# A second pass whose transposes write in another order, and a fifth slot for its rows

### What is the reference?

```python
# first layer
e = concatenate([u, i])                  # x, each part through a small matrix
h = adj @ (adj.T @ e)
x1 = layernorm(x + layernorm_affine(h) + x)
# second layer, adj again
hid = tanh(concatenate([x1, t]) @ W1 + b1)
XB = x1 @ B.T
u_comm = adj @ XB - sum(adj, axis=1) * XB
out = layernorm(x1 + hid @ W2 + b2 + u_comm)
```

### What does the change do?

The transposes write the 32 turned rows of a block next to each other, where they stood four elements apart before, so the sums come out in another order of rows, and ScalarE's copy sorts them, in two copies, one for each piece. `raw2` has five slots, and `xS` lies in the first of them; piece n goes to slot (n + 1) mod 5, so the first four pieces leave `xS` alone, and the fifth (loaded by GpSimd) waits until the products from `xS` are made.

```diff
@@ constants
-SLOTS = 4
+SLOTS = 5
+FIRST = 4
@@ tiles of the second pass
-            xS = sb("xS", [D, SETS, Q, BLK], scope=second)
             raw2 = sb("raw2", [P, SLOTS, RB, QW], scope=second)
+        xS = raw2[0:D, 0, :, :].rearrange("k b c -> k (b c)").rearrange("k (s q c) -> k s q c", q=Q, c=BLK)
+        def slot_of(n):
+            return (n + 1) % SLOTS
@@ wait_slot, before a load of piece n
             if n >= SLOTS:
                 m, c = divmod(n - SLOTS, PIECES)
                 eng.wait_ge(tt_made, PIECES * TPG * m + PIECES * (TPG - 1) + c + 1)
+            elif n == SLOTS - 1:
+                eng.wait_ge(zm_mm, SETS // ZB)
             else:
@@ ScalarE, finish(m)
-                act.copy(accT[:, m % 2, :].rearrange("p (c x e) -> p c x e", c=PIECES, e=SHARES),
-                         acc(m).rearrange("p (c e x) -> p c x e", c=PIECES, e=SHARES)).then_inc(acc_copied, 1)
+                for c in range(PIECES):
+                    rows = slice(c * PROWS, (c + 1) * PROWS)
+                    act.copy(accT[:, m % 2, rows].rearrange("p (i b e) -> p i b e", b=RB, e=SHARES),
+                             acc(m)[:, rows].rearrange("p (b e i) -> p i b e", b=RB, e=SHARES)).then_inc(acc_copied, 1)
@@ VectorE, second pass
-                        blocks = raw2[:, n % SLOTS, :, h * TJ * BLK:(h + 1) * TJ * BLK].rearrange("p b (j c) -> p j b c", c=BLK)
+                        blocks = raw2[:, slot_of(n), :, h * TJ * BLK:(h + 1) * TJ * BLK].rearrange("p b (j c) -> p j b c", c=BLK)
                         rows = slice(c * PROWS, (c + 1) * PROWS)
-                        dve.transpose(tt[:, v % TBUF, :, rows].rearrange("p j (r b) -> p j b r", r=BLK), blocks).then_inc(tt_made, 1)
+                        dve.transpose(tt[:, v % TBUF, :, rows].rearrange("p j (b r) -> p j b r", r=BLK), blocks).then_inc(tt_made, 1)
@@ TensorE, the waits for the copy of the sums
-                pe.wait_ge(acc_copied, m + 1)
+                pe.wait_ge(acc_copied, PIECES * (m + 1))
```

More of the change, by code:

```diff
@@ L216, in build @@
         zm_mm, zm_copied = sem("zm_mm"), sem("zm_copied")
-        raw2_sp = [sem(f"raw2_sp{c}") for c in range(SLOTS)]
-        raw2_act = [sem(f"raw2_act{c}") for c in range(SLOTS)]
+        raw2_sp = [sem(f"raw2_sp{n}") for n in range(FIRST)]
+        raw2_act = [sem(f"raw2_act{n}") for n in range(FIRST)]
         raw2_pool = [sem(f"raw2_pool{c}") for c in range(SLOTS)]
@@ L240, in load_quarter @@
             src = quarter(n, q).rearrange("(x e) c -> e x c", e=SHARES)
-            eng.dma_start(raw2[q * BLK:(q + 1) * BLK, n % SLOTS, :, :], src).then_inc(landed, 16)
+            eng.dma_start(raw2[q * BLK:(q + 1) * BLK, slot_of(n), :, :], src).then_inc(landed, 16)
         def load_vgroup(eng, J, first_col, v, quarters, landed):
@@ L335, in store @@
                 sp.dma_start(out_v[:, m * G2:(m + 1) * G2, :], R[:, m * G2:(m + 1) * G2, :]).then_inc(stored, 16)
-            for n in range(SLOTS):
+            for n in range(FIRST):
                 wait_slot(sp, n)
                 for q in (0, 1):
-                    load_quarter(sp, n, q, raw2_sp[n % SLOTS])
+                    load_quarter(sp, n, q, raw2_sp[n])
             for m in range(NG2):
@@ L448, in load_piece @@
                 for q in (2, 3):
-                    load_quarter(act, n, q, raw2_act[n % SLOTS])
-            for n in range(SLOTS):
+                    load_quarter(act, n, q, raw2_act[n])
+            for n in range(FIRST):
                 load_piece(n)
@@ L554, in _ @@
                     for q in (0, 2, 1, 3):
-                        load_quarter(pool, n, q, raw2_pool[n % SLOTS])
+                        load_quarter(pool, n, q, raw2_pool[slot_of(n)])
                 finish(m - 2)
@@ L710, in piece_in @@
             def piece_in(n):
[L712 to L715, removed]
+                if n < FIRST:
+                    dve.wait_ge(raw2_sp[n], 32)
+                    dve.wait_ge(raw2_act[n], 32)
                 else:
-                    dve.wait_ge(raw2_pool[slot], 16 * Q * (n // SLOTS))
+                    dve.wait_ge(raw2_pool[slot_of(n)], 16 * Q * ((n - FIRST) // SLOTS + 1))
             dve.wait_ge(p2_done, 2 * NG * NB)
@@ L942, in _ @@
                 if m >= 2:
-                    pe.wait_ge(acc_copied, m - 1)
+                    pe.wait_ge(acc_copied, PIECES * (m - 1))
                 for t in range(TPG):
```

### What does the profiler show before the change?

The page is one execution under the profiler, slowest core; times in us unless marked ns, Lnnn a source line. Parts: engine busy times, 40 slices in busy tenths (PEclk is TensorE's granted clock), DMA queues, the critical chain, the costliest instruction groups (busy, mean ns, idle before and its releaser), DMA issues.

```text
span 990.0 us, 16666 instructions
## 1 busy us (share of the span) xinstructions
PE 847.4 (86%) x6662; PEld 575.6 (58%) x6662; DVE 548.5 (55%) x437; ACT 212.8 (21%) x378; POOL 192.2 (19%) x326
## 2 busy tenths in 40 slices
PE   6889999999999999999999999667767667666674
PEld 4667777767677777777776778334434334343342
DVE  1232322223232323232224644999999999999994
ACT  1433323232333222333322451000000000000000
POOL 3210000000000000000001540253443443443522
PEclk9999999999999999999999995987798888888887
DMA  8999999999999999999981214688779788788750
GB/s 255 290 279 265 270 273 265 261 268 270 265 271 263 262 267 271 274 263 252 286 207 66 95 54 190 235 274 304 285 263 332 268 282 300 275 296 315 258 211 5
DMA packets 171766, 244.61 MB, mean 247 GB/s; under 512 B 38508, under 2 KB 100052, under 8 KB 171732
## 3 DMA queue, kind: packets, MB, share of 16 engines
q1 hardware_dynamic: 98480, 128.65, 46.5%
q0 software_dynamic: 39168, 94.45, 26.5%
q10 hardware_dynamic: 34084, 21.03, 8.7%
HBM read 242.72 MB, written 1.31 MB: 246 GB/s over the span
## 4 chain that ended last, share of the span: by engine, by line
PE 55%; DVE 35%; issue 3%; SPq 3%; DMA 2%; ACT 1%; POOL 0%; DVEq 0%; ACTq 0%; POOLq 0%
DVE tt L731 34%; PE ps L818 18%; PE ps L789 17%; PE ps L774 13%; PE ps L800 2%; DMA raw<-in_adj_dram 1%; PE ps L882 1%; SPq L321 1%; DMA rawq<-in_adj_dram 1%; PE ps L887 1%; PE ps L895 1%; PE ps L864 1%; SPq L293 1%; PE ps L756 1%; SPq L307 0%
## 5 line engine op out<-in xcount | busy, mean ns | idle before, releaser
L731 DVE STREAM_TRANSPOSE tt<-raw 128x1280 f32<-128x1280 f32 x160 | 369.3, 2456 | 10.6 <-DMA raw<-in_adj_dram 10.6
L950 PE MATMUL ps<-tt,Zm 128*64 128x256 f32 x1600 | 239.2, 457 | 114.1 <-DVE tt L731 113.2
L950 PEld LDWEIGHTS ps<-tt,Zm 128*64 128x64 f32 x1600 | 133.7, 160 | 210.4 <-DVE tt L731 107.1
L605 DVE TENSOR_TENSOR hT<-hT,ps 128x512 f32<-128x512 f32 x100 | 68.7, 687 | 336.1 <-PE ps L818 336.1
L393 ACT COPY AT<-ps 128x1024 f32<-128x1024 f32 x140 | 134.8, 1015 | 286.7 <-PE ps L818 286.3
L789 PE MATMUL ps<-raw,E 128*64 128x256 f32 x1600 | 190.3, 382 | 0.0
L789 PEld LDWEIGHTS ps<-raw,E 128*64 128x64 f32 x1600 | 114.0, 138 | 57.8 <-issue 2.3
L774 PE MATMUL ps<-ident,raw 128*128 128x128 f32 x1120 | 137.6, 276 | 0.0
L818 PE MATMUL ps<-AT,y 128*64 128x256 f32 x1120 | 136.3, 385 | 0.0
L774 PEld LDWEIGHTS ps<-ident,raw 128*128 128x128 f32 x1120 | 121.0, 141 | 24.7 <-issue 24.2
L241 POOL DMA_DIRECT2D raw<-in_adj_dram x144 | 92.8, 651 | 40.5 <-DVE tt L731 39.4
(11 more groups left out here) (83 smaller groups left out, 393.3 us busy)
## 6 DMA issues: line engine op xcount, KB each, us to landing
raw<-in_adj_dram SPq DMA_DIRECT2D x100, 1024.0 KB, 10.2
raw<-in_adj_dram POOLq DMA_DIRECT2D x144, 640.0 KB, 10.5
rawq<-in_adj_dram ACTq DMA_DIRECT2D x120, 128.0 KB, 6.4
rawq<-in_adj_dram SPq DMA_DIRECT2D x120, 128.0 KB, 7.8
raw<-in_adj_dram SPq DMA_DIRECT2D x8, 640.0 KB
raw<-in_adj_dram ACTq DMA_DIRECT2D x8, 640.0 KB
out_dram<-X SPq DMA_DIRECT2D x20, 64.0 KB, 1.7
X<-in_x_dram SPq DMA_DIRECT2D x1, 512.0 KB, 9.7
```

The source lines that it names most:

```text
L605: dve.tensor_tensor(cols, cols, ps[:, BANK_P2 + g % 2, :], ALU.add).then_inc(h_added, 1)
L731: dve.transpose(tt[:, v % TBUF, :, rows].rearrange("p j (r b) -> p j b r", r=BLK), blocks).then_inc(tt_made, 1)
L950: ins = pe.matmul(acc(m)[half:half + D, :], Zm[:, k, :], tt[:, v % TBUF, i, :], start=(k < 2), stop=(k >= SETS - 2))
```

### How fast was the old version?

| | us |
|---|---|
| median of 3 runs | 994.71 |
| lowest, highest | 991.2, 994.88 |
| the profiled execution | 991.84 |
| its span | 990.0 |

### Did it help?

Run time went down by 4.9%.

The kernel takes 944.92 us (median of 4 runs, 942.6 to 947.11) against 993.71 us before (median now of 4 runs): a ratio of 0.9512, with a 95% interval of 0.9481 to 0.9543. It is 49 us faster. The profiled execution has a span of 942.7 us.

The account below looks back on a forecast made before the run. VectorE's transposes were taken to bound the second pass, then the loads: 14.8 us a step instead of 18.6, saving about 68 us over 18 loaded steps from 993.71 us, hence 926 us, range 908 to 956.

Parts of the forecast that it names:

- VectorE set the pace: Second pass: VectorE busy in every microsecond from 700 to 900, eight transposes a step taking 18.6 us; TensorE and DMA have slack.
- the pace would then pass to the loads: Second pass: transposes fall to about 12.2 us a step, so loads, 14.5 us a step at 361 GB/s, take over.
- The price of the new transpose: Second pass: a transpose of 1280 elements with adjacent writes takes about 1.53 us, against 2456 ns with strided writes.
- The sum: Second pass: the forecast's reckoning, 14.8 us a step instead of 18.6, saving about 68 us over 18 loaded steps.
- The rival: Second pass: strided read costs the time, transposes stay 2.33 us, second copy adds 0.37 us: 1002 us; slower, chance 0.03.
- The second copy of the sums: Each of 20 steps: priced at 0.37 us like the first, added to the time only in the slower case.
- the length of a step: Second pass: a step of 256 rows was estimated at 14.8 us instead of 18.6.
- GpSimd's order of work: Second pass: GpSimd issues loads only behind its finishing work, so about 13 us into another step.
- TensorE's clock: Product groups: 2.38 us at full clock, 3.91 in another; steadier work should keep it up, yet may take part of the gain.
- The fifth slot: Loads of the second pass: lets a piece wait in flight, with no separate size given.

### Why was the prediction right in its direction and size, and where it was short?

**The cause of the gain.** The 49 us come from the transposes' write order alone: with only that and the sorting copies that it calls for, four slots and all else as before, the kernel took 938.54 us against 994.85 us; with only the fifth slot it took 995.66 us. A transpose of 1280 elements a partition that writes its rows next to each other comes every 1.41 us, where one that writes every fourth element came every 2.33 us.

**That VectorE set the pace** was right. It was busy without a break, and its idle time before these transposes went from 10.6 to 102.1 us once they were cheap; that the pace would then pass to the loads was right too, though not to their rate, as is told below.

**The price of the new transpose** was read from one of the same form in the first pass, 1222 ns for 1024 elements, and scaled to 1.53 us. It measured 1477 ns in the page's mean, 1.41 us from one to the next. The sum set the 1.53, which is such a mean, against a pace of 2.33 us from one to the next; by the same measure it is 2456 against 1477 ns, or 2.33 against 1.41 us. The rival, that the strided read sets the price, fell: the read is unchanged. The Trainium skill (SBUF — State Buffer, Specifications (TRN2)) says that SBUF, the memory of these tiles, has 16-byte lines and wants two or more accesses in a line for full bandwidth. The trace agrees in direction: floats that were written 16 bytes apart cost 1.82 ns each and adjacent ones 1.10 ns (2.33 and 1.41 us by 1280); no run here tried a stride between.

**The second copy of the sums** was left out of the sum as off the path, and rightly: a pair takes 0.43 us where one copy took 0.37 us, and the write order with both copies gained all that the change did.

**The step that failed is the length of a step.** I gave 14.8 us a step, near the transfer time of its 5.24 MB at an average 361 GB/s, with the issue about 13 us into another step; it measured 15.89 us. Counted from the first transpose of the step whose second product group the finishing work follows, the issue came after 14.6 to 21.4 us (eight batches of loads between 707 and 818 us). Over 18 steps the 1.1 us make 20 us, and the miss is 19 us (944.92 against 926). Two errors lie in it, one against the other. The rate was too low, which alone would have made the forecast too long: with the loads issued in time the queue moved 387 to 405 GB/s in every slice, and a step took 13.41 us. And the pace was not the rate but a loop: the last load of a batch lands 14.69 us after its issue, one transpose, two product groups (6.05 us) and the finishing work follow, and only then does GpSimd issue the next batch; two steps are 31.45 us. I had named GpSimd's order of work as a brake, but the sum priced little more than the transfers: the time from issue to landing and the product groups before the finishing work hardly stood in it. With the loads issued one piece earlier, ahead of the finishing work, and the five slots kept, the kernel took 894.89 us, 50 us less. So that the measured time lies within my range is in part luck: had the rate alone set the pace, at 13.41 us a step, it would have come out below the range.

**TensorE's clock** takes a part inside that loop, as I feared, but doesn't set the pace. Rows of the view by windows after (TensorE's busy us come second, the granted clock stands third from the end):

```profile
709.00:710.00 1.00, 0.00 (x0) 0.00 (x0) 0.39 (x1) 0.00 (x0) 1.00 (x3) 1.00 0.68 71
...
711.00:712.00 1.00, 0.73 (x4) 0.59 (x6) 1.00 (x2) 0.00 (x0) 1.00 (x3) 0.50 0.85 292
...
713.00:714.00 1.00, 1.00 (x8) 0.67 (x6) 1.00 (x2) 0.00 (x0) 0.00 (x0) 0.50 0.92 272
...
718.00:719.00 1.00, 1.00 (x12) 0.64 (x12) 1.00 (x2) 0.22 (x1) 0.62 (x2) 1.00 1.05 400
```

The granted clock goes between 0.50 and 1.00, 1.2 and 2.4 GHz, within one step, and here falls after TensorE has stood idle for transposes, to rise again while it multiplies; two product groups that began at 711.27, just after such a wait, took 6.05 us, with 0.50 granted from 711 to 714, and the two behind them 4.54 us at full clock. In the kernel with earlier loads the two groups right after a wait still took 6.04 us, and the step was 13.41 us all the same. That steadier work would keep the clock up came out only in part: from 700 to 800 us the granted clock was 0.86, and 0.83 before the change.

**The fifth slot** was expected to let a piece wait in flight. It brought nothing, since GpSimd hardly waited for one: between 650 and 900 us its waits for a free slot were 0.5 us in all, and with four slots it waited for none between 650 and 860 us. What held the loads was its own order of work. At the start the slot seems even to have cost some microseconds. The fifth piece's load ran beside those halves of the first four that ScalarE loads, and VectorE stopped for 5.35 us for the fourth piece, where with four slots it went on; the kernel with earlier loads, which has five slots too, stopped there for 5.24 us. By the time of the fourth step the kernel with four slots was 8.3 us ahead, 1.4 us of them from before the second pass; the ratios to the kernel before are 0.9512 (0.9481 to 0.9543) and 0.9423 (0.9366 to 0.948), two intervals that just fail to overlap. That it is this load which costs the difference is read from the traces; a kernel that holds it back was not tried. The Trainium skill (DMA: Bandwidth & Descriptors, SWDGE vs HWDGE vs iDMA) says that inside a DMA engine the loads that GpSimd issues and those that SyncE and ScalarE issue lie in different queues, and the engine takes turns between them; the trace fits this, since the rate rose only from between 205 and 219 GB/s to between 243 and 285 GB/s while both queues ran, and the fourth piece came later.

### What carries over to other kernels?

Look for a second use of the same instruction in the trace before believing that its price is given: a transpose with adjacent writes stood there at 1.19 ns an element beside one at 1.92. When a change takes the pacing engine off the path, follow the whole loop of the next resource, from issue to landing to use to the next issue, and add up its links, instead of dividing bytes by a rate. And a further buffer helps only if someone waits for it: here the wait for a slot was 0.5 us, and what gained 50 us was to move the loads in the issuing engine's order of work.

### What did the hardware show that I had not expected?

The halves of the first four pieces that ScalarE loads, all to partitions 64 to 127, moved alone at 205 to 219 GB/s with a DMA share near 0.5; those that SyncE loads, to partitions 0 to 63, moved alone at 224 GB/s at most. GpSimd's loads of the same quarters, issued to the two halves of the partitions in turn, moved near 400 GB/s. Whether the queue or the alternation makes the difference was not tried. And the DMA engines kept 387 to 405 GB/s for 210 us on end once the loads were issued in time, above the 361 GB/s that their share of the time gave before.
